# Leaving out filler transposes on TensorE ahead of the output projection and of two expert layers

## The diff under test

The constant that holds the numbers of filler transposes is set to zero for all of them. The 19 at the start of the program stay. `keep_up(n)` is a loop of n transposes, so that with zero it issues nothing.

```diff
 WARM_UP = 19
-KEEP_UP = 2, 2, 4, 18, 24
+KEEP_UP = 0, 0, 0, 0, 0
```

## The program it belongs to

```python
x = x + xattn(ctx_768, layernorm(x), mask, ...)      # 4 heads, softmax over 12544 + 128 keys, then @ Wo.T + bo
x = x + moe_top1(layernorm(x), Wg, bg, W1, b1, W2, b2)   # hidden = relu(x @ W1[e] + b1[e]); y = hidden @ W2[e] + b2[e]
x = x + moe_top2(layernorm(x), Wg, W1, b1, W2, b2)       # the two largest of 8 gates, renormalised
```

## Baseline

| | |
|---|---|
| time, median of 3 (lowest, highest) | 359.73 us (359.72, 360.53) |
| profiled execution, its own time | 360.5 us |
| its span | 358.7 us |
| TensorE busy in the span | 350.5 us (98%) |
| TensorE busy, 286 to 296 us | 9.84 of 10.00 us |
| TensorE busy, 296 to 326 us | 29.44 of 30.00 us |
| TensorE busy, 332 to 358.7 us | 23.96 of 26.70 us |
| granted TensorE clock in each of these stretches | 1.00 |
| the 4 transposes before `oT`: start, duration | 291.86 us, 0.60 us |
| ScalarE's copy to `oT`: start, duration | 292.06 us, 0.38 us |
| first matmul that reads `oT`: start | 292.49 us |

### Profiler output for the unedited kernel

The page is one execution under the profiler, slowest core; times in us unless marked ns, Lnnn a source line. Parts: engine busy times, 40 slices in busy tenths (PEclk is TensorE's granted clock), DMA queues, the critical chain, the costliest instruction groups (busy, mean ns, idle before and its releaser), DMA issues. The chain is left out here.

```text
span 358.7 us, 9015 instructions
## 1 busy us (share of the span) xinstructions
PE 350.5 (98%) x2763; PEld 308.6 (86%) x2763; DVE 266.9 (74%) x784; ACT 293.6 (82%) x562; POOL 220.9 (62%) x186
## 2 busy tenths in 40 slices
PE   7989999999999999999999999999999999999996
PEld 6778888888888888888888888888888788998996
DVE  6999789888898888898888988888964323343854
ACT  3789889998889988889988889888998735883874
POOL 4697575665765756756657657567556050776475
PEclk9999999999999999999999999999999999999999
DMA  7844455334554234553201101110000000000000
GB/s 239 264 146 145 142 164 155 104 94 132 162 161 138 81 114 151 161 154 108 81 22 44 44 22 44 30 36 23 0 0 0 2 0 2 4 0 2 0 2 15
DMA packets 21591, 28.56 MB, mean 80 GB/s; under 512 B 1459, under 2 KB 17220, under 8 KB 21572
## 3 DMA queue, kind: packets, MB, share of 16 engines
q1 hardware_dynamic: 21248, 28.25, 25.8%
q10 hardware_dynamic: 324, 0.08, 0.1%
HBM read 28.20 MB, written 0.13 MB: 79 GB/s over the span
## 5 line engine op out<-in xcount | busy, mean ns | idle before, releaser
L407 POOL TENSOR_TENSOR k_rs<-k_ms,minus_half 128x8 f32<-128x8 f32 x49 | 88.5, 1805 | 80.6 <-DVE k_ms L755 80.3
L761 DVE TENSOR_TENSOR e_lo<-e_f,e_hi 128x512 fp32r<-128x512 f32 x98 | 67.3, 687 | 9.0 <-ACT e_hi L527 7.4
L520 ACT ACTIVATE e_f<-s_banks,bias 128x512 f32<-128x512 f32 x98 | 66.7, 680 | 5.0 <-PE s_banks L1003 4.9
L527 ACT ACTIVATE e_hi<-e_f 128x512 fp32r<-128x512 f32 x98 | 61.7, 630 | 3.9 <-PE bank L1033 1.5
L749 DVE TENSOR_REDUCE k_ss<-k_sq 128x8 f32<-128x512 f32 x49 | 33.3, 680 | 32.8 <-ACT k_sq L501 32.6
L414 POOL TENSOR_TENSOR kn<-k_sb,k_rs 128x512 f32<-128x512 f32 x49 | 52.4, 1069 | 6.4
L985 PE MATMUL bank<-wk_hi,xT 128*128 128x256 f32 x196 | 53.6, 295 | 0.4 <-ACT kT L512 0.4
L1003 PE MATMUL s_banks<-q,kT 64*128 64x128 f32 x784 | 50.8, 279 | 0.0
L985 PE MATMUL bank<-wk_lo,xT 128*128 128x256 f32 x196 | 50.7, 281 | 0.0
L1003 PEld LDWEIGHTS s_banks<-q,kT 64*128 64x128 f32 x784 | 45.8, 188 | 4.3 <-issue 4.2
L1022 PE MATMUL bank<-e_hi,x_hl 128*128 128x512 f32 x98 | 44.5, 454 | 0.0
(11 more groups left out here) (179 smaller groups left out, 765.5 us busy)
## 6 DMA issues: line engine op xcount, KB each, us to landing
x_in<-in_ctx SPq DMA_DIRECT2D x49, 192.0 KB, 2.4
w<-in_L_attn_W SPq DMA_DIRECT2D x8, 1024.0 KB, 5.8
w<-in_L_ffn_W SPq DMA_DIRECT2D x8, 1024.0 KB, 5.8
w<-in_wkvT SPq DMA_DIRECT2D x2, 256.0 KB, 5.2
w<-in_wlkvT SPq DMA_DIRECT2D x1, 512.0 KB, 5.7
w<-in_wqT SPq DMA_DIRECT2D x1, 256.0 KB, 4.7
woT<-in_woT SPq DMA_DIRECT2D x1, 256.0 KB, 6.1
x_nat<-in_x SPq DMA_DIRECT2D x1, 128.0 KB, 2.3
```

The source lines that it names most:

```text
L407: gp.tensor_tensor(k_rs[:], k_ms[:], minus_half[:, 0:2 * H], ALU.pow).then_inc(k_rs_ready, 1)
L520: act.activation(e_f32[:, j].rearrange("p (a n) -> p a n", a=2), s_banks[:, 2 * (r % 2):2 * (r % 2) + 2, j * 2 * P:(j + 1) * 2 * P], ACT.E ...
L527: act.activation(e_hi[:, j], e_f32[:, j], ACT.Copy).then_inc(e_hi_ready, 1)
L761: dve.tensor_tensor(e_lo[:, j], e_f32[:, j], e_hi[:, j].bitcast(F32), ALU.subtract).then_inc(e_split, 1)
```

## A guess before measuring

TensorE was taken to bound the expert layers, but the normalisation where the transposes are removed. From 359.73 us, about 0.1 us direct gain and one clock fall losing 2.5 us gave 362.2 us, range 359.4 to 364.8 us.

## On the chip

The edit cost 1.2% of the run time.

| | before | after |
|---|---|---|
| median (lowest, highest) | 359.73 us (359.72, 360.53), 4 executions | 364.02 us (362.66, 366.68), 4 executions |
| ratio, 95% interval | | 1.0116 [1.0088, 1.0144] |
| profiled execution, its own time | 360.5 us | 365.16 us |
| its span, mean granted clock | 358.7 us, 1.00 | 363.3 us, 0.98 |

The kernel became 1.2% slower. The four executions after the change took 365.16, 362.88, 362.66 and 366.68 us at mean granted clocks of 0.98, 0.99, 0.99 and 0.975: they scatter over 4 us, and the slower ones have the lower clock. The execution of 365.16 us is the profiled one; of the other three only the time, the span and the mean clock are known.

A forecast was written before the change was run, and what follows sets the result against it.

The forecast's parts named there:

- the transposes lay off the path: Ahead of both expert layers TensorE waits for VectorE's `lat` anyway; removing the 24 returns at most 0.07 us, direct gain about 0.1 us.
- the clock would fall: After idling about 2.1 and 2.6 us before the expert layers, TensorE's next work runs at half speed; slower by over 0.3%: 0.56.
- it would fall at one of the two places: One clock fall, before either the first or the second expert layer, expected to give 362.2 us.
- case of two falls: The clock falls before both the first and the second expert layer, giving 364.7 us.
- The size of a fall: In an expert layer, a slow stretch of 5 us at half speed loses half of it, 2.5 us.
- gaps of 2 to 3 us could be too short: Before the expert layers the idling is too short for a clock fall; time stays 359.7 us; chance of within 0.3%: 0.40.
- the four before the output weights give nothing: The four transposes before `oT` end just as ScalarE's copy does, so their removal gains nothing.

## Looking back

### Why the prediction was right, and in which steps it was off

What happened: the time rose from 359.73 to 364.02 us because TensorE's clock fell to half at the two places where the filler transposes had kept it at work, and the first 16 matmuls of each expert layer (the hidden layer of its first expert) then took 3.75 us instead of 2.02 in the profiled execution. The two slow stretches cost 2.23 and 2.43 us there, together the whole 4.6 us by which the span grew.

- **That the transposes lay off the path: right.** The prediction said that the chain of waits books the 24 as path, but that VectorE's normalisation ends when they do, so that at most 0.07 us comes back. After the change TensorE again went on about 0.05 us behind the normalisation, having idled 2.09 and 2.60 us. The chain of waits of the kernel before has them, together with the two of `lat`, in its row `324.71 3.04 PE bank L963 x26` (start and duration in us). The 24 looked like 2.8 us to be saved and were worth nothing.
- **That the clock would fall: right.** It was argued from the start of the program, where 19 transposes after idle time took 0.227 us each against 0.116 later. In the trace after, the granted clock reads 0.50 for 6.8 us at each place, and the matmuls take nearly twice as long. With the 18 alone taken out the kernel took 361.54 us against 360.32 on the same chip, and its profile has a slow stretch in the first layer only; with the 24 alone taken out it took 361.71 us, and its profile has one in the second layer only. In two of ten executions without the 24 the clock held, and they took 359.75 and 360.38 us: the idle time costs nothing where the clock stays. The Trainium skill, page TensorE: Matmul & The Clock Gate, section What's actually happening, says that the reduced clock is the default and that activity lifts it; the trace agrees, with 0.50 after the idle time and 1.00 again after work. The section HAM oscillation — how this bites in real kernels has waits of TensorE as the cause of such a return, and the trace agrees with that too. But here a gap of 2.09 us, with 0.44 us of work and 0.56 us more of waiting behind it, was enough, shorter than the gaps that the section warns of, and the measurement decides.
- **That it would fall at one of the two places: wrong.** The forecast of 362.2 us rested on one fall as the likeliest case; its own case of two falls had 364.7 us. The profiled execution had both falls and took 365.16 us. Without the 18 all seven executions had a mean clock below 1.00, without the 24 eight of ten, so with both taken out two falls are the likelier case. Where the clock fell in the three executions that weren't profiled isn't known. The measured rise of 4.3 us is nearer to the 5.0 us of two falls than to the 2.5 us that were forecast, and it lay within the range because the range reached up to two falls.
- **The size of a fall, 2.5 us for a stretch of 5 us: mis-sized, in both directions.** A stretch lasted 6.8 us in the profile of the full change (2.23 and 2.43 us lost) and 3.4 us in the two profiles with the 18 or the 24 alone taken out. There the way from the first hidden matmul to the first matmul of an expert's second product (L1188) took 6.11 us instead of 4.52 (without the 18) and 5.64 instead of 4.07 (without the 24), so 1.6 us each were lost. The 6.8 us stretches began in idle time, which costs nothing: at the first layer the clock fell 1.25 us before TensorE had anything to do. Two short stretches would make about 3.2 us; the two executions at 0.99, with 362.66 and 362.88 us, are 2.9 and 3.2 us above the kernel before and fit that better than one long stretch, which would cost 2.2 to 2.4 us; no timeline of them was taken. The median of 364.02 us is the middle between the executions of 362.88 and 365.16 us. That it comes near 364.7 us is partly luck: stretches longer than assumed and stretches shorter than assumed offset each other.
- **That gaps of 2 to 3 us could be too short, as the way to the other side:** it occurs, but rarely: in two of ten executions without the 24 and in none of seven without the 18.
- **That the four before the output weights give nothing: right.** With these four alone left out the kernel took 360.36 us against 360.32.

Left open is what decides between a short and a long stretch, and where the kernel before lost its clock in two of its 28 executions: no timeline of those was taken. The four transposes may have a part in it, since the profile with long stretches is the one in which they were missing too; leaving out the 4 and the 18 together wasn't tried. More time at half speed isn't bound to that, though: with the 18 alone taken out and the 4 in place, two of seven executions had mean clocks of 0.991 and 0.986, below the 0.995 of the profile with a stretch of 3.4 us. The slowest execution of the full change, 366.68 us, isn't accounted for either. A mean clock of 0.975 over its span of 364.9 us is about 18 us at half speed (0.025 of clock missing, divided by 0.50, times 364.9 us), more than the 13.7 us of the two stretches in the profile.

### What to carry to other kernels

A filler on an idle engine that ends no later than the wait behind it cost nothing here, whatever the chain of waits booked on it; to see what its removal gives, find the other engine's row that ends the same wait. Where TensorE waits for a serial chain of a few microseconds ahead of a stage that it bounds itself, ask what its clock will be when it comes back, and judge by several executions with their mean granted clock beside each time, since one execution may keep the clock and the next not. Filling the gaps half, with 9 transposes instead of 18 and 12 instead of 24, was not enough here: seven of ten executions had a mean clock of 0.995 or less. Filled to the end, two of 28 had.

### What the runs showed that was not expected

- The time follows the mean granted clock across all kernels that ran on the chip of the experiments (the kernel before, and those with the 18, the 24, the 4 or half of each left out): at 0.999 or 1.00 the executions took 359.46 to 360.92 us, at 0.994 or 0.995 they took 361.22 to 362.37 us, at 0.990 or 0.991 they took 363.40 and 363.43 us, at 0.985 or 0.986 they took 364.18 and 365.54 us.
- The clock may fall after the work has begun again. In the profile of the full change it fell 0.8 us after the last matmul before the first gap (293.54 to 294.38 us); without the 18 alone it fell at 296.48 us, 3.3 us after that matmul, when two transposes had already run at full speed. Without the 24 alone it fell at 327.70 us, again behind two transposes at full speed.
- The four slow stretches that were profiled in the expert layers had two lengths only: two of 3.4 us and two of 6.8 us.
- Half speed at the start of the program isn't in the clock records. In the kernel before, the windows from 0 to 8 us read 1.00, while the 19 transposes took 0.227 us each against 0.116 us later. In the slow stretches of the expert layers, where the records read 0.50, 16 matmuls of the same size took 3.75 us, 0.234 us each. So at the start the durations tell of half speed, and the clock column doesn't.
